# Idle matmuls before each norm's transposes in a two-block vision tower on one core

### What is the reference?

```python
h = _L0_tok_ref(x, ...)                       # patch projection, norm, FFN, 8-head attention, FFN
h = h + _L0_attn_ref(_layernorm(h), ...)      # attention with a single head of 64 features
h = h + _L0_ffn_ref(_layernorm(h), ...)       # 4-head causal attention with rotary tables, top-2 of 8 experts
h = h + _L1_attn_ref(_layernorm(h), ...)      # linear attention, two norms of its own, a gelu layer
h = h + _L1_ffn_ref(_layernorm(h), ...)       # top-1 of 8 experts with a capacity
```

```python
def _layernorm(x, axis=-1, eps=1e-05):
    m = jnp.mean(x, axis=axis, keepdims=True)
    v = jnp.var(x, axis=axis, keepdims=True)
    return (x - m) / jnp.sqrt(v + eps)
```

### What was edited?

Only the table of idle matmuls changes. Entries are added ahead of the waits for the normalized rows: 10 at `h0`, 11 at `n2` (into bank 2, as bank 0 holds a result there), 18 at `r3`, 14 at `x5` and 34 at `x7`, each only before the first half. The entry at `late_setup`, which stands just before the wait for `x1`, grows from 10 to 18. The entry at `n2T`, ahead of the projections of the single-head attention, shrinks from 14 to 6. In all there are 269 idle matmuls instead of 182.

```diff
 KEEP_CLOCK = {
     ("in_conv", 0): (17, 1), ("conv_f", 0): (14, 1), ("conv_f", 1): (10, 0), ("g0", 0): (4, 0), ("fT", 1): (7, 0),
-    ("p8", 1): (18, 2), ("o8T", 0): (7, 1), ("g1", 0): (4, 0), ("n2T", 0): (14, 0), ("r3T", 0): (10, 0),
+    ("p8", 1): (18, 2), ("o8T", 0): (7, 1), ("g1", 0): (4, 0), ("n2T", 0): (6, 0), ("r3T", 0): (10, 0),
     ("p4", 0): (4, 0), ("pT4", 2): (14, 0), ("fl", 0): (10, 0), ("fs", 0): (10, 1), ("moeT", 0): (4, 0),
-    ("x5T", 0): (7, 0), ("late_setup", 0): (10, 0), ("g5", 1): (1, 0), ("oh1b", 1): (10, 0), ("disp", 0): (7, 0),
+    ("h0", 0): (10, 0), ("n2", 0): (11, 2), ("r3", 0): (18, 0), ("x5", 0): (14, 0), ("x7", 0): (34, 0),
+    ("x5T", 0): (7, 0), ("late_setup", 0): (18, 0), ("g5", 1): (1, 0), ("oh1b", 1): (10, 0), ("disp", 0): (7, 0),
 }
```

### What does the profiler show before the change?

One profiled execution on the slowest core, in us unless ns is written; L12 is line 12 of the kernel. 1 busy time (PEld: TensorE's weight loads), 2 busy tenths in 40 slices (PEclk: granted clock), 3 DMA queues, 4 the chain that ended last, 5 costly groups with the idle time before them and its releaser, 6 DMA issues. The chain is left out here.

```text
span 174.9 us, 2496 instructions
## 1 busy us (share of the span) xinstructions
PE 140.3 (80%) x901; PEld 100.6 (58%) x901; DVE 98.5 (56%) x365; ACT 59.1 (34%) x127; POOL 45.3 (26%) x44
## 2 busy tenths in 40 slices
PE   7794999988689747998857799995899570998980
PEld 5683665776557534975635456643556140577980
DVE  4017018855820364775388787674256538795745
ACT  3010457695612302005105575563152150204500
POOL 2003030959410022000071087631100305006300
PEclk9999579999955555559999999999555555559995
DMA  4999910000000000000000000000000000000001
GB/s 116 404 279 415 288 24 0 0 4 2 0 4 2 0 0 0 4 0 0 0 0 0 2 0 0 4 0 0 0 0 0 4 2 0 0 0 0 4 0 30
DMA packets 2713, 6.94 MB, mean 40 GB/s; under 512 B 941, under 2 KB 1325, under 8 KB 2446
## 3 DMA queue, kind: packets, MB, share of 16 engines
q1 hardware_dynamic: 2702, 6.79, 11.9%
HBM read 6.66 MB, written 0.13 MB: 39 GB/s over the span
## 5 line engine op out<-in xcount | busy, mean ns | idle before, releaser
L1095 PE MATMUL ps<-idle 128*128 128x256 bf16 x182 | 31.7, 337 | 1.4 <-DVE idle L443 1.2
L1095 PEld LDWEIGHTS ps<-idle 128*128 128x128 bf16 x182 | 21.1, 120 | 8.1 <-DVE idle L443 1.2
L377 POOL TENSOR_TENSOR hgs<-hgb,hgs 128x512 fp32r<-128x512 f32 x9 | 11.6, 1292 | 13.4 <-ACT hgs L1034 13.4
L1089 PE MATMUL ps<-con_s,x 128*64 128x128 f32 x12 | 3.6, 398 | 10.8 <-DVE x L813 5.9
L948 ACT ACT_TABLE_LOAD x8 | 10.3, 1283 | 0.8 <-PEq L1617 0.7
L1330 PE MATMUL ps<-fs,f13h 128*128 128x512 f32 x22 | 9.7, 442 | 0.0
L687 DVE TENSOR_TENSOR hgb<-asil,ps 128x512 f32<-128x512 f32 x11 | 7.5, 687 | 3.7 <-ACT asil L1028 3.7
L1028 ACT ACTIVATE asil<-ps 128x512 f32<-128x512 f32 x11 | 6.5, 598 | 6.6 <-PE ps L1331 6.6
L1331 PE MATMUL ps<-fs,f13l 128*128 128x512 f32 x22 | 8.7, 393 | 0.0
L1089 PEld LDWEIGHTS ps<-con_s,x 128*64 128x64 f32 x12 | 1.1, 135 | 12.8 <-DVE x L813 6.6
L703 DVE TENSOR_TENSOR hgb<-hgb,ps 128x512 f32<-128x512 f32 x11 | 7.5, 684 | 1.1 <-PE ps L1337 0.6
(11 more groups left out here) (291 smaller groups left out, 318.3 us busy)
## 6 DMA issues: line engine op xcount, KB each, us to landing
pat_s<-in_pat SPq DMA_DIRECT2D x3, 512.0 KB, 5.1
f_s<-in_f SPq DMA_DIRECT2D x1, 1408.0 KB, 10.4
m_s<-in_m SPq DMA_DIRECT2D x1, 1024.0 KB, 12.2
m_s<-in_m SPq DMA_DIRECT2D x1, 512.0 KB, 14.1
con_s<-in_con SPq DMA_DIRECT2D x1, 410.5 KB, 6.2
fw_s<-in_fw SPq DMA_DIRECT2D x1, 352.0 KB, 12.9
rows_s<-in_rows SPq DMA_DIRECT2D x1, 256.0 KB, 7.7
w_s<-in_w SPq DMA_DIRECT2D x1, 213.3 KB
```

The costliest lines, as they stand in the source:

```text
L377: pool.tensor_tensor(hgs[:, i % RING, 1], hgb[:, i % RING], hgs[:, i % RING, 0], ALU.subtract).then_inc(S["hgl"], 1)
L1095: pe.matmul(ps[:, b, 0:HALF], idle[:, 0:P], idle[:, 0:HALF], start=True, stop=True)
```

### How long did it take before?

| | |
|---|---|
| three runs | 178.52, 178.88, 182.36 us; median 178.88 us |
| the profiled execution | span 174.9 us from first to last instruction |
| TensorE busy (matmuls) | 140.3 us, 80% of the span, 901 matmuls |
| of these, idle matmuls (line 1095) | 182, 31.7 us |
| VectorE, ScalarE, GpSimd busy | 98.5, 59.1, 45.3 us |
| mean granted TensorE clock | 0.784 of full speed |

### What did the forecast say?

TensorE's clock, near 0.50 after the norms' gaps, was taken to bound most touched stages. Savings of 14.5 us, plus 1 for two doubtful gaps, less 2 for falling clocks, gave 13.5 us: 165.4 us, range 158.5 to 173.0.

### Faster or slower?

The edit saved 3.3% of the run time.

The changed kernel takes 172.48 us (median of 4 runs, 172.08 to 173.1) against 178.7 us (median of 4 runs, 178.1 to 182.36). The ratio is 0.9666 with an interval of 0.962 to 0.971: faster by 3.3%. That is 6.2 us where 13.5 us were forecast.

The account below looks back on a forecast made before the run.

Parts of the forecast that it names:

- TensorE bounds the edited stages at half clock: In most touched stages a matmul ends the stage at clock near 0.50; eight FFN matmuls take 3.48 us, 1.99 at full clock.
- The waits left over at the norms are short enough for the clock to hold: At the second norm and the gaps of h0, r3 and x5, remainders of about 1 us were expected to leave the clock high.
- left in doubt: The x1 gap keeps over 2 us without work, so the clock might not hold; the last gap was doubted too.
- The terms of the sum: Savings per stage: 14.5 us up to the linear attention, 1 counted for the last two gaps, 2 taken off: 13.5 us.
- first norm: Stage after h0: full clock behind the filled gap saves about 1.5 us.
- single-head: Single-head attention: eight fewer idle matmuls and six at full clock save 2.5 us, the matmuls behind them 3.5; 6 us.
- rotary: Rotary stage: VectorE's 9.07 us becomes the bound, so only 4 us are saved.
- linear attention: Linear attention: half of some 9 us is saved, less ScalarE's exponentials; 3 us.
- the last two gaps: The x1 gap and the 34 idle matmuls' gap: another 4 us if both hold, counted as 1 us.
- The failed step: Whole kernel: 2 us taken off the summed savings for clocks that fall all the same.
- gaps of up to 1.4 us elsewhere left it high: Ground for expecting the clock to hold at h0, r3 and x5, whose remainders come to about 1 us.
- The strongest way to the other side: Clock falls at each norm; idle matmuls overrun by 2 us at the 34, about 1 at r3 and x5: about 180 us.

### Why was the prediction wrong?

The forecast was a gain of 13.5 us; the medians differ by 6.2 us, so it was over twice too large. The direction was right. The mechanism was right in its first half: filling the waits at the norms keeps TensorE's clock up in the stages behind them in most traces. It left out how often the clock falls all the same, there and elsewhere.

**The main cause.** In the first pair of traces the stages around the filled waits gave 17.3 us. TensorE's clock then fell in stretches that the change doesn't touch and that had run at full clock in the trace of before. The dense experts ran at 0.50 from 88.5 to 102 us and took 27.4 instead of 21.5 us; the last block's experts and outputs ran at 0.50 from 150 us and took 22.3 instead of 15.1 us; the router's transposes took 4.6 instead of 3.5 us. That is 14.2 us. With the short waits before the dense experts and before the last block's products filled with idle matmuls as well, these two stretches ran at 1.00 (21.5 and 15.1 us). The median was then 162.85 us, against 180.81 us for the kernel before in the same comparison. Each of the two fillings was traced twice, and the clock held over its stretch both times.

**TensorE bounds the edited stages at half clock: right.** The eight FFN matmuls behind the first norm went from 3.48 to 1.89 us, the single-head attention from 17.5 to 12.8 us. The rotary attention ended up held in part by VectorE, as forecast: the second half of its score matmuls waited 1.66 us for VectorE.

**The waits left over at the norms are short enough for the clock to hold: only in part.** At the first norm (`h0`), the second (`n2`), the rotary attention's (`r3`) and the linear attention's (`x5`) they came to 0.74, 0.74, 0 and 1.07 us. In the first trace no fall followed within 5 us. In two of the other four traces with the change the clock fell at 18 us, some 2 us behind the 0.74 us wait at `h0`. In all five it fell 5.6 to 9.2 us after the start of the transposes at `n2`; that cost little, as most of the low stretch lay over the matmuls and idle matmuls just before `r3`, and the single-head attention took 12.3 to 12.9 us. At the norm of `x1` 2.04 us were left, and the clock fell within 4 us of the end of that wait in all five traces. This gap had been left in doubt.

**The terms of the sum: near in total, but for the first pair of traces alone.** Forecast and measured: first norm 1.5 and 2.7, single-head 6 and 4.7, rotary 4 and 3.3, linear attention 3 and 3.6, the last two gaps 1 and 3.0. So 15.5 forecast, 17.3 measured. The 17.3 us were in part luck: a second trace of the kernel before kept its clock in the single-head attention, which took 12.7 us, no more than with the change. Over the three traces without and the five with the norms' waits filled, the same stages gained 8.7 us on average, and the first block none of it: it took 32.2 us before and 33.5 us with the change, since in three of the five traces the clock fell near its end as well.

**The failed step: only 2 us were taken off for clocks that fall all the same.** The measured term is 14.2 us in the first pair of traces. The 2 us, and the hope that the clock would hold at the short waits, rested on "gaps of up to 1.4 us elsewhere left it high", read from one execution. The 1.4 us wait before the transposes of the gate columns, just ahead of the dense experts, was followed by full clock in one trace of the changed kernel and by 13.5 us at half clock in the other. One trace showed what could happen there, not what does.

**How much of this is the change's doing.** For the dense experts the traces show no difference between the kernels: with the waits ahead of them unfilled they lost clock in one of three traces of the kernel before (the one with six idle matmuls at `n2T`) and in two of three of the changed kernel. For the last block the traces lean towards the change: it lost clock in all three traces with the change and without more idle matmuls there, but in one of three without the change. In the first trace of before the clock was low up to 157.4 us and rose just before the expert products at 159.8 us, and it then held to 171 us; in the changed kernel it was already full at 147 us and fell at 149.9 us, just after those products began. That the earlier rise leads to the later fall was not isolated and stays open. What decides, in one kernel, whether the clock falls at a given short wait stays open too.

**The strongest way to the other side, idle matmuls that overrun their gap at half clock: a small part came about.** The clock fell near `x1` in all five traces, and in three of them it was still low for most of the 34 idle matmuls at the last norm (`x7`). They took 6.5 us, and their stage 11.4 or 11.5 instead of 11.1 us. An overrun of 0.4 us, not the 2 us feared, since the clock rose part way through them.

**Where the falls lie.** Stretches show 0.50 or 1.00, and the falls in two traces of the changed kernel, read from windows of 1 us, lie at 50.9, 78.2, 88.5, 132.8, 143.1, 149.9 us and at 18.0, 38.5, 62.4, 130.6, 151.1 us. The Trainium skill, page "TensorE: Matmul & The Clock Gate", section "What's actually happening", has the gate at one of two ratios, half or full, and the window over which it watches TensorE free-running against the kernel, so that the moment of a change varies from run to run. The traces agree on the two levels and on a moment that varies; here it moved by whole stages.

### What carries over to other kernels?

A clock that holds through a short wait in one trace may fall there in the next, so take two or three traces before counting a stretch as safe, and set the expected gain against the busy stretches that have full clock to lose. When waits are filled to hold the clock, fill also the short ones right before the longest dense stretches. With the norms' waits alone the kernel was 6.2 us faster by the medians, and 3.0 us in a second comparison; with the waits at those two places filled too it was 18.0 us faster, in a third. One comparison with a narrow interval can still hide the spread: the unchanged kernel ran in 170.35 to 193.43 us in the later comparisons, and the changed one in 168.75 to 178.91 us.

### What did the runs show of the hardware?

The wait at which the clock falls can be short. Near the end of the first block TensorE waits 0.59 us for VectorE. In a second trace of the changed kernel the clock fell at the end of that wait, at 38.5 us, and stayed at 0.50 for 17 us; in the first trace it held through the same wait.

Busy matmuls alone didn't bring the clock back. The dense experts kept TensorE busy for 13.50 of 13.50 us at 0.50 in the changed kernel, and for 27.00 of 27.00 us in the kernel before with six idle matmuls at `n2T`. The last block was busy for 16.45 of 16.50 us and never rose. The section "What's actually happening" of the same page of the Trainium skill says that activity releases the throttle; these traces show busy time at half clock that for long didn't.

With the bfloat16 idle matmuls of 256 columns the picture is mixed. In the first trace of the changed kernel the falls at 78.2, 132.8 and 143.1 us ended at 81.6, 136.3 and 146.5 us, in or just behind runs of 10, 34 and 17 of them. But in three other traces the run of 34 stood at half clock for some 5 us before the clock rose, and in the kernel before the run of 14 at 49.98 us passed at half clock from end to end (3.19 us), and the clock rose only at 78.9 us. Whether the kind of matmul matters was not isolated.
